# Two-layer graph network, residual and layer norm: the first row's order of splitting, and the last row's normalisation

### What does this kernel compute?

```
h = relu(adj @ (x @ W1) + b1)
h = relu(adj @ (h @ W2) + b2)
out = layernorm(x + h)          # over the 128 columns, no scale or shift
```

### What was edited?

Seven products of zeros, in place of five, stand ahead of the first block of y. In row 0, x's third block is loaded ahead of chunk 3; TensorE makes y's second block after chunk 0 and its third after chunk 1, where the third came after chunk 2; ScalarE and VectorE split chunk 2 ahead of y's second block and chunk 3 ahead of y's third. In the last row the four turned tiles stand in two banks of PSUM, ScalarE normalises the first two and stores them from its own queue, and VectorE normalises the other two, which SyncE's queue stores.

```diff
-FILLERS = 5
+FILLERS = 7
...
-        def pairs(w):
-
-            return one[:, w % 2, :].rearrange("p (a f b) -> p a b f", a=2, b=2)
+        def turned_pair(w, pair):
+
+            bank = small[:, 0, :] if w == last_row and pair == 1 else one[:, w % 2, :]
+            return bank[:, pair * 2 * D:(pair + 1) * 2 * D]
+
+        def turned_tile(w, t):
+
+            return turned_pair(w, t // 2).rearrange("p (f b) -> p b f", b=2)[:, t % 2, :]
...
-            x_follows = {1: 1, 3: 2}
+            x_follows = {1: 1, 2: 2}
...
-            for w in range(blocks - 5, blocks):
+            for w in range(blocks - 5, last_row):
                 store(w)
-            sp.wait_ge(stored, 16 * blocks)
+            sp.wait_ge(result_by_dve, 1)
+            sp.dma_start(out[last_row, :, BLOCK // 2:], side[:, last_row, BLOCK // 2:]).then_inc(stored, 16)
+            sp.wait_ge(stored, 16 * (blocks + 1))
...
             def normalise(w):
                 act.wait_ge(shift_made, w + 1)
-                for t in range(TILES):
-                    last = nc.scalar.activation(side[:, w, t * D:(t + 1) * D], pairs(w)[:, t // 2, t % 2, :],
+                for t in range(TILES // 2 if w == last_row else TILES):
+                    last = nc.scalar.activation(side[:, w, t * D:(t + 1) * D], turned_tile(w, t),
...
-                    if r == 0 and at < 2:
-                        round_y(at)
-                    if r == 0 and at >= 5 and at % 2 == 1:
+                    if r == 0 and at == 0:
+                        round_y(0)
+                    if r == 0 and at >= 7 and at % 2 == 1:
                         round_y(at // 2)
                     if n in plan.ahead_at:
                         round_ahead(plan.ahead_at[n])
                     if not chunks[n].native:
                         round_chunk(n)
+                    if r == 0 and at in (2, 3):
+                        round_y(at - 1)
...
             for w in range(blocks - 2, blocks):
                 root(w)
                 normalise(w)
+            act.wait_ge(result_made, blocks)
+            act.dma_start(out[last_row, :, :BLOCK // 2], side[:, last_row, :BLOCK // 2]).then_inc(stored, 16)
...
+            def normalise_second_half():
+                dve.wait_ge(shift_made, blocks)
+                for t in range(TILES // 2, TILES):
+                    last = nc.vector.tensor_scalar(side[:, last_row, t * D:(t + 1) * D], turned_tile(last_row, t),
+                                                   inverse[:, last_row % 2, t:t + 1], shift[:, last_row % 2, t:t + 1],
+                                                   ALU.mult, ALU.add)
+                last.then_inc(result_by_dve, 1)
...
-                    if n == 0:
-                        sum_y(1)
-                    if n == 2:
-                        sum_y(2)
+                    if n < 2:
+                        sum_y(n + 1)
```

More of the change, by code:

```diff
@@ L214, in gnn_kernel @@
         x_again_in = [sem(f"x_again_in{r}") for r in rows]
+        result_by_dve = sem("result_by_dve")
         turned, measured, rooted = sem("turned"), sem("measured"), sem("rooted")
@@ L461, in measure @@
                 for pair in range(TILES // 2):
-                    last = nc.vector.bn_stats(stats[:, w % 2, 6 * pair:6 * pair + 6],
-                                              one[:, w % 2, pair * 2 * D:(pair + 1) * 2 * D])
+                    last = nc.vector.bn_stats(stats[:, w % 2, 6 * pair:6 * pair + 6], turned_pair(w, pair))
                 last.then_inc(measured, 1)
+            def normalise_second_half():
[5 more added lines that the diff above has]
+                last.then_inc(result_by_dve, 1)
             def invert(w):
@@ L495, in _ @@
                         rest_of_z(r - 1)
-                    if r == 0 and at < 2:
-                        rest_of_y(at)
-                    if r == 0 and at >= 5 and at % 2 == 1:
+                    if r == 0 and at == 0:
+                        rest_of_y(0)
+                    if r == 0 and at >= 7 and at % 2 == 1:
                         rest_of_y(at // 2)
@@ L506, in _ @@
                         rest_of_chunk(n)
+                    if r == 0 and at in (2, 3):
+                        rest_of_y(at - 1)
             for s in plan.leaving:
@@ L528, in _ @@
             invert(last_row)
+            normalise_second_half()
         @block.tensor
@@ L593, in turn @@
                 for t in range(TILES):
-                    last = nc.tensor.transpose(pairs(w)[:, t // 2, t % 2, :], side[:, w, t * P:(t + 1) * P], id_sb[:, :])
+                    last = nc.tensor.transpose(turned_tile(w, t), side[:, w, t * P:(t + 1) * P], id_sb[:, :])
                 last.then_inc(turned, 1)
```

### Where does the old version spend its time?

How to read it: one execution, slowest core, us unless ns; L and a number is a source line. 1 busy time by engine, 2 the same in 40 slices (tenths; PEclk the granted TensorE clock), 3 DMA queues, 4 the chain that set the end, 5 groups by cost and what they waited for, 6 DMA issues and landing times.

```text
span 1449.4 us, 16816 instructions
## 1 busy us (share of the span) xinstructions
PE 1439.4 (99%) x6450; PEld 1187.0 (82%) x6450; DVE 1052.4 (73%) x1032; ACT 871.3 (60%) x916; POOL 0.2 (0%) x4
## 2 busy tenths in 40 slices
PE   9999999999999999999999999999999999999998
PEld 7888888888888888888888888888888888888776
DVE  6888877777777777767676667667667567667886
ACT  5777766666655555556555555545545455556785
POOL 0000000000000000000000000000000000000000
PEclk9999999999999999999999999999999999999999
DMA  9999999889888888888888888888887788988994
GB/s 371 355 387 343 344 350 319 306 319 328 300 287 304 292 302 289 284 283 286 280 280 277 267 278 278 262 268 278 259 269 264 254 257 280 327 304 310 339 353 167
DMA packets 122335, 431.23 MB, mean 298 GB/s; under 512 B 13840, under 2 KB 14224, under 8 KB 122256
## 3 DMA queue, kind: packets, MB, share of 16 engines
q1 hardware_dynamic: 122112, 430.10, 86.5%
q10 hardware_dynamic: 144, 0.07, 0.0%
HBM read 425.92 MB, written 4.19 MB: 297 GB/s over the span
## 4 chain that ended last, share of the span: by engine, by line
PE 99%; DVE 0%; DMA 0%; ACT 0%; issue 0%; ACTq 0%
PE one L563 16%; PE one L565 16%; PE one L567 16%; PE again L563 9%; PE again L567 9%; PE again L565 9%; PE two L565 7%; PE two L563 7%; PE two L567 7%; PE again L559 1%; PE small L585 1%; PE small L574 1%; PE one L594 0%; DMA w_sb<-w 0%; PE one L559 0%; DVE a_lo L416 0%
## 5 line engine op out<-in xcount | busy, mean ns | idle before, releaser
L416 DVE TENSOR_TENSOR a_lo<-a_raw,a_hi 128x1024 fp32r<-128x1024 f32 x775 | 941.9, 1223 | 355.1 <-ACT a_hi L326 312.9
L326 ACT CAST a_hi<-a_raw 128x1024 fp32r<-128x1024 f32 x775 | 810.6, 1050 | 524.6 <-PE two L567 371.7
L563 PE MATMUL one<-a_hi,y_lo 128*128 128x512 f32 x1012 | 396.3, 392 | 1.3 <-DVE a_lo L416 1.3
L565 PE MATMUL one<-a_hi,y_hi 128*128 128x512 f32 x1012 | 393.8, 389 | 0.0
L567 PE MATMUL one<-a_lo,y_hi 128*128 128x512 f32 x1012 | 393.8, 389 | 0.0
L563 PEld LDWEIGHTS one<-a_hi,y_lo 128*128 128x128 f32 x1012 | 190.0, 188 | 40.5 <-issue 2.1
L567 PEld LDWEIGHTS one<-a_lo,y_hi 128*128 128x128 f32 x1012 | 189.9, 188 | 39.5
L565 PEld LDWEIGHTS one<-a_hi,y_hi 128*128 128x128 f32 x1012 | 190.1, 188 | 38.4
L563 PE MATMUL again<-a_hi,z_lo 128*128 128x512 f32 x538 | 214.9, 399 | 0.1
L567 PE MATMUL again<-a_lo,z_hi 128*128 128x512 f32 x538 | 209.6, 390 | 0.0
L565 PE MATMUL again<-a_hi,z_hi 128*128 128x512 f32 x538 | 209.4, 389 | 0.0
(11 more groups left out here) (66 smaller groups left out, 307.8 us busy)
## 6 DMA issues: line engine op xcount, KB each, us to landing
a_raw<-a_t SPq DMA_DIRECT2D x787, 512.0 KB, 5.1
side<-x_t SPq DMA_DIRECT2D x16, 256.0 KB, 8.2
x_again<-x_t SPq DMA_DIRECT2D x16, 256.0 KB, 4.3
out<-side SPq DMA_DIRECT2D x16, 256.0 KB, 5.5
z_lo_place<-a_t SPq DMA_DIRECT2D x6, 512.0 KB, 7.1
y_hi_place<-a_t SPq DMA_DIRECT2D x3, 512.0 KB, 6.4
w_sb<-w ACTq DMA_DIRECT2D x1, 64.0 KB, 3.6
w_sb<-w SPq DMA_DIRECT2D x1, 64.0 KB, 4.8
```

Of the source, the lines that this page charges most:

```text
L326: nc.scalar.copy(hi(n), raw(n)).then_inc(a_hi_made, 1)
L416: nc.vector.tensor_tensor(lo(n), raw(n), hi(n), ALU.subtract).then_inc(a_lo_made, 1)
L563: nc.tensor.matmul(total(s), lo_of[:, c.kb, k], hi(n)[:, t, :], start=begins, stop=False, skip_group_check=goes_on)
L565: nc.tensor.matmul(total(s), hi_of[:, c.kb, k], hi(n)[:, t, :], start=False, stop=False, skip_group_check=goes_on)
```

### How fast was the old version?

| | |
|---|---|
| median of three runs | 1451.41 us |
| the profiled execution's own time | 1451.21 us |
| its span in the trace | 1449.4 us |
| mean granted TensorE clock | 0.999 |
| busy, TensorE | 1439.4 us (99%) |
| busy, VectorE | 1052.4 us (73%) |
| busy, ScalarE | 871.3 us (60%) |
| data moved, mean rate | 431.23 MB, 298 GB/s |

### What happened to the run time?

The kernel needs nearly the same time, 0.17% less.

The changed kernel takes 1448.79 us (median of 20 runs, 1448.39 to 1449.70), the kernel before 1451.44 us (median of 20, 1450.78 to 1451.91). The ratio is 0.9983, with a 95% interval of 0.9976 to 0.9989: 2.65 us faster by the medians.

The account below looks back on a forecast made before the run. TensorE was taken as busy nearly the whole span, so either end counts only by what it moves on TensorE's path. 1451.4 less 1.2 (opening) less 0.7 (end) gave 1449.5 us, range 1448.2 to 1450.8 us.

Parts of the forecast that it names:

- both places of the gain: Opening: 0.9 to 1.5 us saved, 1.2 likeliest; end of the kernel: 0.7 us saved.
- y's third block, 0.89 us, goes into the wait for chunk 2: Opening, TensorE: these 0.89 us move ahead of chunk 2 into its 1.25 us wait, if x's third block has landed.
- Chunk 2 starts 3.1 us after its landing, at 12.4 to 13.1 us: Opening: splitting starts at landing (9.3 to 10 us), y_lo comes behind a_lo; against 13.06 us, 0 to 0.6 us more gained.
- The zero products delay y's first block by 0.2 us, and most of what a faster pace gives waits for x's second block and chunk 2: Opening, TensorE: seven at 0.5 us end near 4.5 us, closing the idle 0.78 us; most gain from faster products waits.
- the sum: Whole kernel: 1451.4 less 1.2 us for the opening and 0.7 us for the end gives 1449.5 us.
- The cap: Opening: if first products run faster, most of the gain waits for x's second block and chunk 2; no separate size.
- The end saves 0.7 us: Last row: ScalarE's normalising falls from 1.50 to 0.75 us beside VectorE; two queues' smaller stores take about as long as one.
- The feared way to the other side: Opening: late x's third block and y_lo delay chunk 2, losing 1.5 us against 0.7 won at the end: 1452.2 us.

### Why was the prediction right, and what it mis-sized?

The forecast was 1449.5 us, with 1448.2 to 1450.8 us; measured were 1448.79 us against 1451.44 us. The direction, the class (within 0.2%) and both places of the gain were right; the gain was 2.65 us (2.50 by the means of the same runs) and not 1.9.

The main cause of the measured outcome is the opening: TensorE gets to chunk 4 sooner, in the two profiled executions at 16.19 us in place of 17.61, and what follows until the end is as long as it was. Two things bring this, in separate shares; here they are given by the means of 11 runs each, since the runs of one of these kernels lie in two heaps. First, two further zero products fill the pause ahead of y's first block, and TensorE reaches its full pace early in chunk 0 (at 6.20 us in the trace with the zero products added alone, against 9.49 us with the changed end alone), so y's second block, its splitting and chunk 2 come earlier: added alone to the kernel with only the end changed, they took it from 1450.84 to 1449.57 us (medians 1451.08 and 1449.49). Second, y's third block is made while TensorE waits for chunk 2 and no longer after it: with the seven zero products in place, this move (with the earlier load of its x) took the kernel from 1449.57 to 1448.75 us (medians 1449.49 and 1448.71), and the two sets of runs do not overlap. Both together gave 2.1 us, and the changed end alone 0.6 us (1451.43 to 1450.84), in sum the 2.7 us between the kernel before and the kernel with these three changes. The changed order of splitting, by contrast, added nothing to them (median 1448.71 us without it, 1448.79 with it). With five zero products and y's third block moved it was worth 0.8 us (1449.97 to 1449.16 us by the medians, with ranges that overlap), so it can stand in for the greater part of what the zero products bring.

Point by point:

- *y's third block, 0.89 us, goes into the wait for chunk 2.* Right: about 0.83 us by the means, with five zero products as with seven (1.11 and 0.78 us by the medians).
- *Chunk 2 starts 3.1 us after its landing, at 12.4 to 13.1 us.* Right for the changed kernel: its rounding begins at 9.51 us on the landing, and chunk 2 at 12.47 us, 2.96 us later; the landing itself, estimated at 9.3 to 10 us without a row, came at 9.49 us. But the gain was not owed to the new order of splitting, as the step had it. With the old order put back alone chunk 2 began at 12.02 us: the zero products bring y's second block forward, so that it is rounded first and chunk 2's rounding still begins at 9.57 us.
- *The zero products delay y's first block by 0.2 us, and most of what a faster pace gives waits for x's second block and chunk 2.* With that the sum gave the earlier start of chunk 2 only 0 to 0.6 us. This is the step that was mis-sized. There was no such delay (y's first block at 4.39 us in place of 4.33: seven zero products took 3.35 us, not 3.5). And the faster pace was worth 1.26 us alone (1.59 by the medians), or 0.37 us once the new order of splitting is there as well. The cap was real: y's second block did wait for its x, until 8.26 us. But the start it was measured from, chunk 2 at 13.06 us, came from one execution in which TensorE reached its full pace early: at 8.45 us, the earliest of the four traces with five zero products (the others: 9.49 to 10.22 us). In an execution of the kernel with the changed end alone that lies at its median, and whose opening code is that of before, loads still took 0.34 us at 8.96 us and chunk 2 began at 13.68 us; with seven zero products added it began at 12.46 us, 1.22 us earlier. So the opening brought about 2.0 us by the means of the runs (1450.84 us with the changed end alone, 1448.86 for the changed kernel), where the sum had 1.2 and at most 1.5; the profiled pair by itself, 1.42 us, lies within that.
- *The end saves 0.7 us.* Right: ScalarE's last normalising fell from 1.50 to 0.80 us, and the way from the addition of x to the end from 7.47 to 6.84 us. With the changed end alone the mean of the runs fell by 0.6 us, the median by 0.28 us only (ratio 0.9997, 0.9988 to 1.0006, an interval that holds both). Two stores on two queues took about as long as the one had, as the step said: 2.4 to 2.5 us from issue to the end, against 2.4 us.

Of the 0.75 us by which the gain was larger than forecast, the profiled pair shows only 0.2 (spans 2.1 us apart); the other 0.55 is that the profiled execution of before lay 0.23 us under its median and that of after 0.32 us over its own.

The feared way to the other side, x's third block landing late and y_lo behind a_lo holding up chunk 2, did not come: y's third block followed chunk 1 without a wait for its x, and y_lo cost 0.44 us of wait ahead of chunk 2.

What stays open: whether the two further products or the closed pause bring the full pace forward, and what makes TensorE reach its full pace earlier in one execution than in another.

### What carries over to other kernels?

In an opening, look for work that stands behind a wait in the engine's order but needs nothing of what is waited for: moved in front, it was gained nearly whole here (0.83 of 0.89 us). Two cures for the same late start, here the zero products and the new order of splitting, did not add up: by the medians the new order of splitting was worth 0.8 us with five zero products and nothing with seven (1448.71 us without it, 1448.79 with it), and only runs with each of them alone show it. A gain of a few tenths of a microsecond in this opening is less than one execution differed from another (chunk 2 began at 13.06 and at 13.68 us with the same opening code), so don't take its base from one trace, and where the runs of a kernel lie in two heaps, look at the mean beside the median.

### What did the runs show of the hardware?

**The first products ran at half the later pace, and for longer when a pause stood ahead of y's first block.** In the kernel before, the third and the fourth weight load of chunk 0 took 0.34 us each and began 0.86 us apart (at 7.05 and 7.91 us), and the next load, at 8.61 us, took 0.19 us; in the changed kernel the third and the fourth took 0.19 us each and began 0.43 us apart (at 6.87 and 7.30 us). The trace holds a record of the granted clock, with entries of a start, a length and a granted share, and its first entry, of share 1.0, begins within the opening. With five zero products TensorE stood idle for 0.78 to 0.99 us ahead of y's first block, and the entry begins at 8.45 us in the kernel before and at 9.49, 9.80 and 10.22 us in the three other such traces. With seven, TensorE stood idle there for 0.12 us at most, and it begins at 3.95, 6.20, 6.25 and 6.62 us. In all eight traces the 128x128 weight loads that ended before that moment took 0.29 to 0.34 us, and those that began after it, up to 14 us, 0.19 us. Whether the closed pause or the two further products did it was not separated.

**A clock of 1.00 in the profile's windows can mean that nothing was recorded.** In the kernel before, the stretch below ends ahead of the first entry (8.45 us), its loads took up to 0.34 us, and it still reads 1.00 (stretch, its length, busy time and count on TensorE, its weight loads, VectorE, ScalarE and GpSimd, then granted clock, DMA share, GB/s):

```profile
6.00:8.00 2.00, 2.00 (x5) 0.97 (x5) 0.45 (x1) 0.99 (x2) 0.00 (x0) 1.00 0.90 304
```

The same view reads 0.50 from 1446 to 1449 us, where the record has an entry of share 0.5, from 1445.46 us on. The last 3.96 us of the span at that share make the mean of 0.999, so the mean leaves the opening out. That TensorE ran at half pace ahead of the first entry is read from the durations (0.86 us against 0.43 us), not from an entry.

**The moment of the full pace differed from trace to trace.** The first entry differs by 1.77 us among the four traces with the same five zero products (8.45, 9.49, 9.80 and 10.22 us), and chunk 0 took 3.01, 3.42, 3.62 and 3.62 us in them. In all eight traces the first entry agreed with the durations of the loads.

**In one trace the full pace came after products of zeros alone.** In the kernel with y's third block put back behind chunk 2, the entry at share 1.0 begins at 3.95 us, while TensorE had run nothing but products whose operands are all zero; y's first products then ran at full pace from the start, four in 0.71 us where the changed kernel took 1.22 us:

```profile
4.36 0.71 PE L596 MATMUL again<-w_sb,side 128*128 128x128 f32 x4
```
